# One barrier for all semaphores of a block, an earlier square in loading, and a smaller clear in the mixer

## The chip, the cores and the metric

The kernel runs on one core of a Trainium2 chip, with its five engines: TensorE (PE, with its weight loads as PEld), VectorE (DVE), ScalarE (ACT), GpSimd (POOL) and SyncE (SP), which here only issues DMAs and waits. The metric is the device time of one execution in microseconds. Inputs lie in HBM when it starts, and the output is there when it ends.

## The reference

A model of two layers on 32 sequences of 256 tokens with 128 features, 8192 tokens in all, in float32. Each of the eight parts below is added to its own input after a layer norm; `attn_a` of layer 0 is a pair of mamba scans (forward and backward), `attn_b` of layer 0 a recurrence over time, `ffn` a mixture of eight experts of which each token uses two.

```python
x = L0_attn_a_x
x = x + _L0_attn_a_ref(_layernorm(x, axis=-1), ...)   # two mamba scans
x = x + _L0_ffn_ref(_layernorm(x, axis=-1), ...)      # convolution, experts, RMS norm, feed-forward
x = x + _L0_attn_b_ref(_layernorm(x, axis=-1), ...)   # recurrence
x = x + _L0_ffn_ref(_layernorm(x, axis=-1), ...)
x = x + _L1_attn_a_ref(_layernorm(x, axis=-1), ...)   # local and latent attention
x = x + _L1_ffn_ref(_layernorm(x, axis=-1), ...)      # routed experts
x = x + _L1_attn_b_ref(_layernorm(x, axis=-1), ...)   # causal attention
x = x + _L1_ffn_ref(_layernorm(x, axis=-1), ...)
```

The part of layer 0's `ffn` that the third edit touches begins with a causal convolution of three taps over time, so every sequence needs two columns of zeros ahead of it:

```python
pad = (K - 1) * DIL
xc = jnp.transpose(x, (0, 2, 1))
xc = lax.conv_general_dilated(xc, dw_kernel, window_strides=(1,), padding=((pad, 0),), rhs_dilation=(DIL,), ...)
```

## The kernel before

The activations stay in SBUF through the whole program, features on the 128 partitions and tokens along the free axis, in two tensors `X` (the residual) and `U` (the working copy). Work goes by tiles of `T` = 512 tokens (two sequences), `NT` = 16 tiles. The code is written by hand, engine by engine: a stage opens a block, in which each engine has its own queue of instructions, and they wait for each other by semaphores. At the end of a block all engines meet in a barrier that the block itself writes.

The order of the stages is in `program` (line 3408): `enter` (loading and first layer norm), `mamba`, a small block `pairs_filled`, then for layer 0 `layer_norm`, `l0_moe` (the mixer), `rms_norm`, `l0_feed_forward`, the recurrence (`layer_norm`, `rnn`, `leave_recurrence`), again `l0_moe`, `rms_norm`, `l0_feed_forward`; for layer 1 two small blocks that issue loads of weights, `layer_norm`, a small block that waits for weights (`landed_in`, line 3424), `latent_attention`, `stacked_attention`, another such wait, `l1_ffn`, a small block with a load, `layer_norm`, a wait, `stacked_attention`, `l1_ffn`.

**Semaphores.** A stage gets its semaphores from `signals` (line 38). Each starts at `LEAD` = 64, so that waits of the kind "t - 1" are satisfied from the start. SP raises them one after another (line 42), then all engines meet (line 43). When the stage's context is left, GpSimd clears them (line 45) and all meet again (line 46). A stage that needs several groups (for example one semaphore for each of three buffers) calls `signals` once for each group, so it has as many pairs of barriers. `from_zero` (line 1482) is the same without the raise, for semaphores of indirect DMAs that start at zero; its barriers stand at 1485 and 1488.

**Loading.** `enter` (line 228) brings `X` in five chunks and forms, tile by tile: the mean over features by a matmul (L276), the centered tile in `U` (VectorE, L304), its square (GpSimd, L332), the variance by a matmul (L281), two logarithms and two exponentials (ScalarE, L359 to L366), the normed tile (VectorE, L309), its addition to `X` (GpSimd, L337) and the scaled `U` (VectorE, L314). The squares lie in two buffers, `sq[:, t % 2, :]`, so square t waits for the variance of tile t - 2. GpSimd's queue has, for every t, the square of tile t + 1 and then the addition of tile t; behind the additions of tiles 10 and 11 stands a product `conv_in` (L353) for the mamba stage.

**Mixer.** `l0_moe` (line 849) copies each tile of `U` into one of two padded tiles `upad` of 2 sequences x (2 + 256) columns (GpSimd, L889), and TensorE convolves it (L920). The copies write columns 2 and up; a memset at the start (L903) sets all of `upad` to zero and with it the two columns ahead of each sequence. The first copy waits for the memset. VectorE meanwhile sets another tile, `parts`, to zero (L1116).

Of the kernel before, what the change touches and what calls it, by code (L numbers as in the profile page):

```python
# [19 lines left out]
NT = TOK // T  # L20
LEAD = 64
# [12 lines left out]
PASSED = []  # L34


@contextmanager
def signals(nc, stage, *names):

    sems = [nc.alloc_semaphore(f"{stage}_{name}") for name in names]  # L40
    for sem in sems:
        nc.sync.sem_inc(sem, LEAD)
    nc.all_engine_barrier()
    yield sems
    nc.clear_and_free_semaphores(sems)
    nc.all_engine_barrier()
# [17 lines left out]
def layer_norm(nc, stage, mem, src, dst, affine=None, twice=False, residual=None, route=None, l0=None):  # L64
# [3 lines left out]
    with ExitStack() as ctx:  # L68
# [11 lines left out]
        block = ctx.enter_context(nc.Block())  # L80
# [147 lines left out]
def enter(nc, mem, X, U, x_in, loads):  # L228
# [3 lines left out]
    with ExitStack() as ctx:  # L232
# [12 lines left out]
        block = ctx.enter_context(nc.Block())  # L245
# [79 lines left out]
        @block.gpsimd  # L325
        def _(pool):
            def square(t):
                pool.wait_ge(centered, t + 1 + LEAD)
                pool.sem_inc(PASSED[0], 1)
                pool.wait_ge(var_ready, t - 1 + LEAD)  # L330
                pool.sem_inc(PASSED[0], 1)
                nc.gpsimd.tensor_tensor(sq[:, t % 2, :], U[:, cols(t)], U[:, cols(t)], ALU.mult).then_inc(squared, 1)  # L332

            def add(t):
                pool.wait_ge(normed_ready, t + 1 + LEAD)
                pool.sem_inc(PASSED[0], 1)
                nc.gpsimd.tensor_tensor(X[:, cols(t)], X[:, cols(t)], normed[:, t % 2, :], ALU.add).then_inc(added, 1)  # L337

            nc.gpsimd.memset(mem.empty[:, :], 0.0).then_inc(prepared, 1)
            square(0)  # L340
            for t in range(NT):
                if t + 1 < NT:
                    square(t + 1)
                add(t)
                if t == 10:
                    pool.wait_ge(taps_landed, 16 + LEAD)
                    pool.sem_inc(PASSED[0], 1)
                    pool.wait_ge(mamba_landed, 16 + LEAD)
# [36 lines left out]
def mamba(nc, mem, X, U):  # L385
# [14 lines left out]
    with ExitStack() as ctx:  # L400
# [26 lines left out]
        block = ctx.enter_context(nc.Block())  # L427
# [421 lines left out]
def l0_moe(nc, stage, mem, U):  # L849
# [7 lines left out]
    with ExitStack() as ctx:  # L857
# [19 lines left out]
        block = ctx.enter_context(nc.Block())  # L877
# [7 lines left out]
        def _(pool):  # L885
# [17 lines left out]
            nc.gpsimd.memset(upad[:, :, :, :], 0.0).then_inc(zeroed, 1)  # L903
# [245 lines left out]
def rms_norm(nc, stage, mem, U, weight):  # L1149

    with ExitStack() as ctx:
# [6 lines left out]
        block = ctx.enter_context(nc.Block())  # L1158
# [36 lines left out]
def l0_feed_forward(nc, stage, mem, X, U):  # L1195

    w = mem.w
    with ExitStack() as ctx:
# [4 lines left out]
        block = ctx.enter_context(nc.Block())  # L1203
# [55 lines left out]
def rnn(nc, mem, U, H, split):  # L1259

    w = mem.w
    with ExitStack() as ctx:
# [5 lines left out]
        block = ctx.enter_context(nc.Block())  # L1268
# [72 lines left out]
def leave_recurrence(nc, mem, X, U, H):  # L1341
# [6 lines left out]
    with ExitStack() as ctx:  # L1348
# [8 lines left out]
        block = ctx.enter_context(nc.Block())  # L1357
# [123 lines left out]
@contextmanager  # L1481
def from_zero(nc, stage, *names):

    sems = [nc.alloc_semaphore(f"{stage}_{name}") for name in names]
    nc.all_engine_barrier()
    yield sems
    nc.clear_and_free_semaphores(sems)
    nc.all_engine_barrier()


def pairs_filled(nc, mem):

    with nc.Block() as block:
        @block.sync
        def _(sp):
            sp.wait_ge(mem.filled, 16 * FILLS + LEAD)
# [740 lines left out]
def l1_ffn(nc, stage, mem, X, U, projection, bias, out=None):  # L2237
    with ExitStack() as ctx:
# [18 lines left out]
        block = ctx.enter_context(nc.Block())  # L2257
# [118 lines left out]
def stacked_attention(nc, stage, mem, U, rope, masks, seeds, valid=None, mix=None):  # L2376
# [6 lines left out]
    with ExitStack() as ctx:  # L2383
# [27 lines left out]
        block = ctx.enter_context(nc.Block())  # L2411
# [513 lines left out]
def latent_attention(nc, mem, U):  # L2925
# [6 lines left out]
    with ExitStack() as ctx:  # L2932
# [20 lines left out]
        block = ctx.enter_context(nc.Block())  # L2953
# [454 lines left out]
def program(nc, x_in, consts, consts16, packs, scratch, out):  # L3408

    with ExitStack() as ctx:  # L3410
# [13 lines left out]
        def landed_in(landed, count=16):  # L3424

            with nc.Block() as block:
# [5 lines left out]
        def weights(group, early=False):  # L3432

            uses.append(group)
            with ExitStack() as inner:
# [5 lines left out]
                with nc.Block() as block:  # L3441
# [90 lines left out]
```

## Time and profile before

| | us |
|---|---|
| median of 3 runs | 5618.39 |
| lowest and highest | 5615.66 and 5622.42 |
| the profiled execution | 5612.7 |
| its span, first to last instruction | 5610.9 |
| TensorE busy, share of the span | 4795.4, 85% |
| VectorE | 4215.8, 75% |
| GpSimd | 3273.0, 58% |
| ScalarE | 3087.8, 55% |
| mean granted TensorE clock, of 2.4 GHz | 0.947 |

The span is about 2 us less than the execution's time, since what the runtime does ahead of the first instruction and behind the last isn't in it. Busy time of an engine leaves out instructions that only wait, raise or clear a semaphore. In rows of a timeline the first column is the start in microseconds from the span's start, the second the time it took, and what stands in brackets is the idle time before it and what ended it. A row's `x2` counts instructions merged into one row. Engine names with a q behind them (POOLq, SPq) are the engine's sequencer: semaphores, drains and issues of DMAs.

### The profile page before, as it was taken

Reading aid. Unit: us, or ns where it says so; the run is one execution under the profiler, and the core shown is the slowest. Engines: PE = TensorE matmul, PEld = TensorE weight load, DVE = VectorE, ACT = ScalarE, POOL = GpSimd, SP = SyncE. Lnnn points to the kernel's source line nnn. Section 1 sums busy time; section 2 is a strip of 40 time slices with the busy share of each in tenths; the row PEclk is TensorE's granted clock in tenths of the full one; section 3 lists DMA queues with packets and bytes.
Section 4 is the critical chain, followed back from the end, with each engine's and each line's share of the span. In section 5 each row is a group of like instructions: output and inputs, shape, how many; then the busy total and the mean of one; then the engine's idle time right before and its main releaser. Section 6 shows DMA issues by size and latency. Waiting matters only on the chain. (4 is left out here: it accounts for less than half of the span.)

```text
span 5610.9 us, 80167 instructions
## 1 busy us (share of the span) xinstructions
PE 4795.4 (85%) x23963; PEld 2654.9 (47%) x24074; DVE 4215.8 (75%) x6665; ACT 3087.8 (55%) x5278; POOL 3273.0 (58%) x2333
## 2 busy tenths in 40 slices
PE   5888888989888897998887999976997799975997
PEld 2333333333333353445443555544885355543885
DVE  4999999999999685047765888866885566665885
ACT  5666666666666465245644778742332577752331
POOL 5988889898988453124433444445443555646343
PEclk8999999999999999999988999977997899997997
DMA  2233433432222000100002333203663343412665
GB/s 100 90 121 115 138 127 122 130 110 87 88 88 88 0 1 22 70 0 1 1 11 66 90 89 94 70 27 105 191 196 124 92 98 97 98 29 84 192 194 179
DMA packets 226591, 508.31 MB, mean 91 GB/s; under 512 B 32656, under 2 KB 90384, under 8 KB 214544
## 3 DMA queue, kind: packets, MB, share of 16 engines
q1 hardware_dynamic: 207056, 464.92, 27.2%
q0 software_dynamic: 18176, 37.79, 1.9%
q8 instruction: 189, 3.10, 0.2%
q14 instruction: 210, 1.72, 0.1%
q10 hardware_dynamic: 960, 0.79, 0.1%
HBM read 381.73 MB, written 121.63 MB: 90 GB/s over the span
## 5 line engine op out<-in xcount | busy, mean ns | idle before, releaser
L539 POOL TENSOR_TENSOR mamba_bu<-mamba_du,mamba_b_all 128x1024 f32<-128x1024 f32 x512 | 1198.0, 2360 | 172.6 <-PE psum L633 145.6
L811 DVE TENSOR_TENSOR_SCAN mamba_bu<-psum,mamba_bu 128x512 f32<-128x512 f32 x1024 | 1188.9, 1204 | 67.0 <-POOL mamba_bu L539 33.0
L633 PE MATMUL psum<-mamba_bu,consts 128*128 128x512 f32 x2048 | 961.1, 592 | 8.1 <-issue 4.9
L743 ACT ACTIVATE psum<-mamba_delta,A 128x510 f32<-128x510 f32 x1024 | 682.7, 683 | 373.9 <-DVE mamba_bu L811 360.6
L2035 POOL DMA_INDIRECT results<-ffn_moe_y_rows,ffn_moe_row_of x312 | 302.8, 970 | 484.5 <-DVE ffn_moe_y_rows L2192 409.0
L633 PEld LDWEIGHTS psum<-mamba_bu,consts 128*128 128x128 f32 x2048 | 391.4, 191 | 343.6 <-issue 325.5
L2127 ACT ACTIVATE ffn_moe_act<-ffn_moe_act 128x512 f32<-128x512 f32 x344 | 216.8, 630 | 609.9 <-DVE ffn_moe_act L2156 609.9
L817 DVE TENSOR_TENSOR mamba_bu<-mamba_bu,psum 128x1024 f32<-128x1024 f32 x448 | 536.0, 1196 | 2.7 <-PE psum L618 0.5
L2591 POOL TENSOR_TENSOR loc_q_bd<-loc_q_max,weights_l1a 128x512 fp32r<-128x512 f32 x256 | 275.1, 1104 | 361.6 <-DVE loc_q_max L2847 357.3
L2591 POOL TENSOR_TENSOR cau_q_bd<-cau_q_max,weights_l1b 128x512 fp32r<-128x512 f32 x256 | 258.5, 1043 | 240.5 <-DVE cau_q_max L2847 170.5
L2838 DVE TENSOR_REDUCE cau_top<-psum 128x2 f32<-128x512 f32 (+1 forms) x384 | 258.4, 691 | 183.2 <-PE psum L2661 165.7
L2658 PE MATMUL psum<-consts 128*128 128x256 bf16 (+1 forms) x1024 | 273.4, 308 | 78.8 <-DVE cau_top L2838 34.3
L2838 DVE TENSOR_REDUCE loc_top<-psum 128x2 f32<-128x512 f32 (+1 forms) x384 | 261.0, 686 | 93.4 <-PE psum L2661 83.5
L2251 POOL DMA_INDIRECT pairs<-ffn_sent,ffn_slots x256 | 253.9, 992 | 131.8 <-issue 75.6
L2077 PEld LDWEIGHTS psum<-ffn_moe_w_down,ffn_moe_act 128*128 128x128 f32 x2496 | 320.3, 191 | 19.4
L2077 PE MATMUL psum<-ffn_moe_w_down,ffn_moe_act 128*128 128x128 f32 x2496 | 328.0, 275 | 0.0
L618 PE MATMUL psum<-mamba_parts,consts 128*128 128x512 bf16 x384 | 148.0, 385 | 204.9 <-DVE mamba_bu L817 204.9
L2156 DVE TENSOR_SCALAR ffn_moe_act<-psum 128x512 f32<-128x512 f32 x344 | 237.0, 689 | 109.8 <-PE psum L2046 109.7
L2755 ACT ACTIVATE psum<-consts 128x512 f32<-128x512 bf16 x508 | 305.7, 602 | 16.2
L2044 PE MATMUL psum<-ffn_moe_x,ffn_moe_w_gu 128*128 128x512 f32 x624 | 276.2, 443 | 2.9 <-DVE ffn_moe_x L2151 2.9
L2752 ACT ACTIVATE loc_powers<-psum 128x512 f32<-128x512 f32 x384 | 226.9, 592 | 89.4 <-PE psum L2687 82.4
L618 PEld LDWEIGHTS psum<-mamba_parts,consts 128*128 128x128 bf16 x448 | 43.1, 96 | 477.9 <-DVE mamba_bu L817 341.1
(444 smaller groups left out, 11259.0 us busy)
## 6 DMA issues: line engine op xcount, KB each, us to landing
mamba_b_all<-b_rows SPq DMA_DIRECT2D x256, 512.0 KB, 4.4
ffn_moe_w_gu<-gate_up_parts SPq DMA_DIRECT2D x78, 1024.0 KB, 5.3
pairs<-empty_rows SPq DMA_DIRECT2D x16, 2112.0 KB, 10.4
ffn_moe_got<-pairs SPq DMA_DIRECT2D x78, 264.0 KB, 3.0
ffn_moe_w_down<-in_l_moe SPq DMA_DIRECT2D x78, 256.0 KB, 2.7
mamba_c_rows<-b_rows SPq DMA_DIRECT2D x32, 512.0 KB
qk_rows<-loc_qk SPq DMA_DIRECT2D x16, 1024.0 KB, 8.2
ffn_moe_back<-results SPq DMA_DIRECT2D x32, 512.0 KB, 4.8
```

Of the source, the lines that this page charges most:

```text
L539: nc.gpsimd.tensor_tensor(bu[:, J % BU, :, :], du[:, q % 2, :, :], b, ALU.mult).then_inc(bu_ready, 1)
L633: last = nc.tensor.matmul(ysum[:, h, :], mem.ident, bu[:, J % BU, h, :], start=False, stop=(n == NST - 1), skip_group_check=True)
L743: nc.scalar.activation(by_seq(dA[i % DECAYS])[:, :, 1:S], by_seq(delta[:, q % 2, h, :])[:, :, 1:S], ACT.Exp, scale=mem.A[:, q % 2, h * NST ...
L811: nc.vector.tensor_tensor_scan(bu[:, J % BU, h, :], dA[i % DECAYS], bu[:, J % BU, h, :], 0.0, ALU.mult, ALU.add).then_inc(scanned, 1)
L817: nc.vector.tensor_tensor(bu[:, J % BU, :, :], bu[:, J % BU, :, :], c_bc.unsqueeze(1).to_broadcast([D, 2, T]), ALU.mult).then_inc(weighed_ ...
L2035: nc.gpsimd.indirect_dma_start(results, bass.IndirectOffsetOnAxis(row_of[:, b % RING, s:s + 1], 0), y_rows[:, b % RING, s, :], None).then_ ...
L2044: nc.tensor.matmul(to, weights[0], x[:, i % 2, 0, :], start=True, stop=False)
L2077: last = nc.tensor.matmul(mem.bank[4 + i % 2][:, s * D:(s + 1) * D], act[:, g % 4, s * 128:(s + 1) * 128], w_down[:, i % HELD, c * D:(c + ...
L2591: last = nc.gpsimd.tensor_tensor(q_bd[:, s % 2, g, :, :], q_max[:, s % 2, g, :].unsqueeze(1).to_broadcast([128, GH, 128]), w["quarter"].un ...
L2658: nc.tensor.matmul(to[:, :, c * 128:(c + 1) * 128], mem.ident16, mask.unsqueeze(1).to_broadcast([128, n, 128]), start=(m == 0), stop=False ...
L2755: nc.scalar.activation(mem.bank[T_BANK[number % 2]].rearrange("p (h q) -> p h q", h=GH), t_seeds[number + 2].unsqueeze(1).to_broadcast([12 ...
L2838: nc.vector.tensor_reduce(top[:, s % 2, MAX_ROW + g + 32 * i:MAX_ROW + g + 32 * (i + n - 1) + 1:32], mem.bank[S_BANK[number % 2]].rearrang ...
```

## The change

Three edits.

`signals` no longer writes anything into the program when a group is asked for or given back: it notes new semaphores in `FRESH` and ended ones in `ENDED`. A new function `begin`, called in place of `nc.Block()` by every stage, writes the increments of all fresh semaphores, dealt in turn to the queues of SP, ScalarE, VectorE and TensorE, has GpSimd clear all ended ones, and writes one barrier. `from_zero` has no barriers of its own either. At the end of the program stands one last clear with a barrier. The barrier at a block's end, which the block writes, stays.

In `enter`, GpSimd forms the squares of tiles 0 and 1 first, and then for every t the square of tile t + 2 ahead of the addition of tile t.

In `l0_moe`, the memset covers only the columns 0 and 1 of each padded sequence.

```diff
 PASSED = []
+FRESH = []
+ENDED = []
 
 @contextmanager
 def signals(nc, stage, *names):
 
     sems = [nc.alloc_semaphore(f"{stage}_{name}") for name in names]
-    for sem in sems:
-        nc.sync.sem_inc(sem, LEAD)
+    FRESH.extend(sems)
+    yield sems
+    ENDED.extend(sems)
+
+
+def clear_ended(nc):
+
+    if ENDED:
+        nc.clear_and_free_semaphores(list(ENDED))
+        ENDED.clear()
+
+
+def begin(nc):
+
+    engines = (nc.sync, nc.scalar, nc.vector, nc.tensor)
+    for i, sem in enumerate(FRESH):
+        engines[i % 4].sem_inc(sem, LEAD)
+    FRESH.clear()
+    clear_ended(nc)
     nc.all_engine_barrier()
-    yield sems
-    nc.clear_and_free_semaphores(sems)
-    nc.all_engine_barrier()
+    return nc.Block()
...
-        block = ctx.enter_context(nc.Block())
+        block = ctx.enter_context(begin(nc))
...
             nc.gpsimd.memset(mem.empty[:, :], 0.0).then_inc(prepared, 1)
             square(0)
+            square(1)
             for t in range(NT):
-                if t + 1 < NT:
-                    square(t + 1)
+                if t + 2 < NT:
+                    square(t + 2)
                 add(t)
...
-            nc.gpsimd.memset(upad[:, :, :, :], 0.0).then_inc(zeroed, 1)
+            nc.gpsimd.memset(upad[:, :, :, 0:2], 0.0).then_inc(zeroed, 1)
...
 def from_zero(nc, stage, *names):
 
     sems = [nc.alloc_semaphore(f"{stage}_{name}") for name in names]
-    nc.all_engine_barrier()
     yield sems
-    nc.clear_and_free_semaphores(sems)
-    nc.all_engine_barrier()
+    ENDED.extend(sems)
...
 def program(nc, x_in, consts, consts16, packs, scratch, out):
 
+    FRESH.clear()
+    ENDED.clear()
+    whole_program(nc, x_in, consts, consts16, packs, scratch, out)
+    clear_ended(nc)
+    nc.all_engine_barrier()
+
+
+def whole_program(nc, x_in, consts, consts16, packs, scratch, out):
+
...
-                with nc.Block() as block:
+                with begin(nc) as block:
```

All blocks are opened by `begin` afterwards, the three small ones of `program` and `pairs_filled` among them. There are 26 of them, and one barrier at the end of the program. Counted in the changed code, the 419 increments go to SP (117), ScalarE (105), VectorE (99) and TensorE (98), and GpSimd has 72 clears, each of one range of neighbouring semaphores, where it had 54. The instructions that compute are the same on every engine, and in the same order on all but GpSimd.

GpSimd's queue at the start of loading, before (the line numbers are those of each kernel; the squares are at L332 before and L349 after, the additions at L337 and L354):

```order
L339 MEMSET empty_rows 128x264
L332 ISA
L332 TENSOR_TENSOR enter_sq<-U 128x512 x2
L337 TENSOR_TENSOR X<-X,enter_normed 128x512
L332 TENSOR_TENSOR enter_sq<-U 128x512
L337 TENSOR_TENSOR X<-X,enter_normed 128x512
```

and now:

```order
L356 MEMSET empty_rows 128x264
L349 ISA
L349 TENSOR_TENSOR enter_sq<-U 128x512 x3
L354 TENSOR_TENSOR X<-X,enter_normed 128x512
L349 TENSOR_TENSOR enter_sq<-U 128x512
L354 TENSOR_TENSOR X<-X,enter_normed 128x512
```

Three squares stand ahead of the first addition where two stood, and every later square is ahead of one more addition than before.

GpSimd's queue from the last squares of loading over the boundary to the mamba stage, before (ISA at L45 are clears, the branches lead out of one block and into the next):

```order
L332 TENSOR_TENSOR enter_sq<-U 128x512
L337 TENSOR_TENSOR X<-X,enter_normed 128x512
L332 TENSOR_TENSOR enter_sq<-U 128x512
L337 TENSOR_TENSOR X<-X,enter_normed 128x512 x2
L232 UNCONDITIONAL_BRANCH
L45 ISA x2
L485 UNCONDITIONAL_BRANCH
L487 MEMSET mamba_xpad 128x1036
```

and now:

```order
L354 TENSOR_TENSOR X<-X,enter_normed 128x512
L349 TENSOR_TENSOR enter_sq<-U 128x512
L354 TENSOR_TENSOR X<-X,enter_normed 128x512 x3
L249 UNCONDITIONAL_BRANCH
L51 ISA
L503 UNCONDITIONAL_BRANCH
L505 MEMSET mamba_xpad 128x1036
```

Three additions end the stage where two did. Two clears, each with a barrier behind it, have become one; barriers and increments aren't shown in these lists.

## Rows read from the trace of the kernel before

**Rows 1.** The head of the page.

```profile
span 5610.9 us, 80167 instructions
```

**Rows 2.** Busy time by stretches: stretch and length, engines' busy, clock, DMA; the last sums 20.

```profile
69.32:73.11 3.79, 0.00 (x0) 0.00 (x0) 0.00 (x0) 0.00 (x0) 0.00 (x0) 0.50 0.01 2
...
3678.65:3687.73 9.08, 0.00 (x0) 0.00 (x0) 0.00 (x0) 0.00 (x0) 0.00 (x0) 0.50 0.00 0
...
sum 68.79, PE 0.00 PEld 0.00 DVE 0.00 ACT 0.00 POOL 0.00; mean PE 0.00 PEld 0.00 DVE 0.00 ACT 0.00 POOL 0.00
```

**Rows 3.** Line 42: count, ns min/median/max, first and last start; whole, then 70.2 to 71.65.

```profile
L42 SPq EVENT_SEMAPHORE  x419: 17/17/17, 0.7 to 4972.6; - x140
...
L42 SPq EVENT_SEMAPHORE  x23: 17/17/17, 70.3 to 71.6; - x23
```

**Rows 4.** The same view of lines 43, 46, 45, 1485 and 1488.

```profile
L43 POOLq DRAIN  x50: 34/34/41, 0.7 to 4972.4; - x50
...
L43 DVEq EVENT_SEMAPHORE  x50: 21/21/21, 1.0 to 4972.8; - x50
L43 PEldq EVENT_SEMAPHORE  x50: 51/51/51, 1.0 to 4972.8; - x50
...
L46 POOLq DRAIN  x50: 34/34/40, 69.5 to 5610.3; - x50
...
L45 POOLq EVENT_SEMAPHORE_RANGE_CLEAR  x50: 44/46/178, 69.4 to 5610.2; - x50
...
L1485 POOLq DRAIN  x4: 34/34/34, 3682.0 to 4972.1; - x4
...
L1488 POOLq DRAIN  x4: 34/37/40, 4317.4 to 5609.7; - x4
```

**Rows 5.** Timeline of loading, 27 to 33.3 us.

```profile
27.03 1.04 POOL L332 TENSOR_TENSOR enter_sq<-U 128x512 f32<-128x512 f32 x1
...
28.13 1.12 PE L281 MATMUL psum<-enter_sq,consts 128*128 128x512 f32 x2 [1.93 <-POOL enter_sq L332]
...
29.09 1.02 PE L276 MATMUL psum<-X,consts 128*128 128x512 f32 x2
...
29.29 0.69 ACT L359 ACTIVATE enter_log<-psum,consts 128x512 f32<-128x512 f32 x1 [1.64 <-PE psum L281]
...
31.08 0.69 DVE L309 TENSOR_TENSOR enter_normed<-U,psum 128x512 f32<-128x512 f32 x1 [1.97 <-ACT psum L363]
...
31.52 0.69 ACT L359 ACTIVATE enter_log<-psum,consts 128x512 f32<-128x512 f32 x1
...
31.95 1.28 POOL L337 TENSOR_TENSOR X<-X,enter_normed 128x512 f32<-128x512 f32 x1 [1.64 <-DVE enter_normed L309]
...
32.34 0.68 DVE L304 TENSOR_TENSOR U<-X,psum 128x512 f32<-128x512 f32 x1
...
33.18 1.05 POOL L332 TENSOR_TENSOR enter_sq<-U 128x512 f32<-128x512 f32 x1
```

**Rows 6.** Source lines 332, 337 and 353 in GpSimd's queue.

```profile
L332 POOL TENSOR_TENSOR enter_sq<-U x16: 1034/1041/1049, 10.3 to 61.5; 128x512 f32<-128x512 f32 x16
...
L337 POOL TENSOR_TENSOR X<-X,enter_normed x16: 1258/1272/1278, 15.5 to 67.4; 128x512 f32<-128x512 f32 x16
...
L353 POOL TENSOR_TENSOR conv_in<-weights_taps,weights_mamba x2: 1996/2168/2341, 48.9 to 53.4; 128x1024 f32<-128x1024 f32 x2
```

**Rows 7.** Timeline at the first mixer's start, and a small memset at 4973 us.

```profile
1907.39 0.96 POOL L903 MEMSET ffn_moe_upad<- 128x1032 f32 x1 [3.35 <-POOLq L43]
1908.32 3.47 DVE L1116 MEMSET ffn_moe_parts<- 128x4096 uint32 x1 [3.33 <-PEq L43]
1908.56 1.17 POOL L889 COPY ffn_moe_upad<-U 128x512 f32<-128x512 f32 x2 [0.21 <-POOL ffn_moe_upad L903]
...
4973.00 0.10 POOL L1651 MEMSET ffn_front_ones<- 128x8 f32 x1
```

**Rows 8.** Busy time by stretches in the mamba stage (columns as in rows 2).

```profile
92.00:117.00 25.00, 12.17 (x17) 4.17 (x17) 10.78 (x10) 13.24 (x19) 19.06 (x9) 0.59 0.41 147
...
217.00:317.00 100.00, 90.93 (x216) 37.32 (x218) 96.63 (x86) 66.38 (x95) 88.66 (x41) 1.00 0.26 91
```

More of the change, by code:

```diff
@@ L244, in enter @@
         x_landed = ctx.enter_context(signals(nc, "enter_x", *[str(c) for c in range(len(X_CHUNKS))]))
-        block = ctx.enter_context(nc.Block())
+        block = ctx.enter_context(begin(nc))
         gamma = w["gamma_a"]
@@ L426, in mamba @@
         c_landed = ctx.enter_context(signals(nc, "mamba_c_landed", *"01"))
-        block = ctx.enter_context(nc.Block())
+        block = ctx.enter_context(begin(nc))
         def front(q):
@@ L876, in l0_moe @@
              "turned", "rows", "x_high", "x", "ye", "expert", "spread", "weighed", "paired", "summed", "out", "out_read"))
-        block = ctx.enter_context(nc.Block())
+        block = ctx.enter_context(begin(nc))
         rev = mem.const["rev"].unsqueeze(1).to_broadcast([128, CB, NE])
@@ L1157, in rms_norm @@
             nc, stage, "squared", "var", "log", "rstd", "scaled"))
-        block = ctx.enter_context(nc.Block())
+        block = ctx.enter_context(begin(nc))
         @block.gpsimd
@@ L1202, in l0_feed_forward @@
             nc, stage, "down", "g", "up", "branch", "added"))
-        block = ctx.enter_context(nc.Block())
+        block = ctx.enter_context(begin(nc))
         @block.tensor
@@ L1267, in rnn @@
         split.allocate(ctx)
-        block = ctx.enter_context(nc.Block())
+        block = ctx.enter_context(begin(nc))
         by_time = U[:, :].rearrange("p (b t) -> p t b", b=NSEQ)
@@ L1356, in leave_recurrence @@
              "mean_x", "x_centered", "x_squared", "var_x", "x_logged", "rstd_x", "x_scaled"))
-        block = ctx.enter_context(nc.Block())
+        block = ctx.enter_context(begin(nc))
         def over_tiles(*steps):
@@ L2256, in l1_ffn @@
         moe = l1_experts(nc, ctx, stage + "_moe", mem, X, U, plan, front, out)
-        block = ctx.enter_context(nc.Block())
+        block = ctx.enter_context(begin(nc))
         @block.sync
@@ L2410, in stacked_attention @@
         heads_out = [mix.both[:, i, 0, :] for i in range(2)] if mix is not None else [sb("heads_out%d" % i, D)[:, :] for i in range(2)]
-        block = ctx.enter_context(nc.Block())
+        block = ctx.enter_context(begin(nc))
         S_BANK, T_BANK, O_BANK = (0, 1), (2, 3), (4, 6)
@@ L2952, in latent_attention @@
         kept = ctx.enter_context(signals(nc, "lat_kept", *"01"))
-        block = ctx.enter_context(nc.Block())
+        block = ctx.enter_context(begin(nc))
         T_BANK = (3, 4)
@@ L3424, in landed_in @@
         def landed_in(landed, count=16):
-            with nc.Block() as block:
+            with begin(nc) as block:
                 @block.sync
@@ L3440, in weights @@
                 (landed,) = inner.enter_context(signals(nc, "load_%s%d" % (group, len(uses)), "landed"))
-                with nc.Block() as block:
+                with begin(nc) as block:
                     @block.sync
```

## The prediction

> **What bounds the kernel now.** I read the page's head first: a span of 5610.9 us [rows 1], and the profiled execution's own time of 5612.7 us lies 1.8 us around it. Then I asked what the change can touch, since the chain that ended last belongs to the last expert stage, which keeps its instructions. The stages run one after another, each in a block that all engines leave together, so between two stages nobody works. The view of busy time by stretches shows this: I laid one stretch over each of the 20 places where only the lines of `signals`, `from_zero` and their barriers run. In all 20 every engine's busy column is 0.00, and they add up to 68.79 us [rows 2]. That is 1.2% of the span, and none of it is hidden. The largest is ahead of the first expert stage, 9.08 us; the one between loading and the mamba stage is 3.79 us.
>
> What they consist of, by the rows of the source lines: 419 increments of line 42, all on SP, 17 ns each but, by first and last start, (71.6 - 70.3) / 22 = 0.059 us apart [rows 3]. That is 419 x 0.0585 = 24.5 us in which four engines wait for SP. (I use 0.0585, since the ends are rounded.) And barriers: 50 at line 43, 50 at line 46, and four each at 1485 and 1488, 108 in all, with 54 clears among them on GpSimd [rows 4]. In the stretches lie also 7 exits of small blocks with nothing but a wait or a weights' DMA, which stay. I put them at 0.4 us each, and 0.4 us for each of the three DMA issues in them, 4.0 us together. Then 68.8 - 24.5 - 4.0 = 40.3 us are left for 108 barriers and the clears in them: 0.37 us each.
>
> **The change part by part. Boundaries.** After the change each of 27 places where a block begins or the program ends has one barrier: 81 fewer, 81 x 0.37 = 30.0 us. The 419 increments are dealt to four queues, and a barrier waits for the longest. SP gets 117 of them, TensorE 98. At SP's spacing the longest queues take 117 x 0.0585 = 6.8 us instead of 24.5, 17.7 us less. But an increment on another engine is not in the trace. A barrier's semaphore instruction lasts 17 ns on SP, 21 on VectorE and 51 on TensorE [rows 3, 4]. So TensorE's spacing is bounded by SP's 0.0585 from below and by three times that, 0.175, from above. I take 0.0585 + 0.034 (the longer instruction) = 0.093, near the lower end, since 34 ns is what differs: 98 x 0.093 = 9.1 us, 2.3 more than SP's; the upper end is 17.2 us, 10 more. Clears go up from 54 to 72, since semaphores that end out of order are no longer one range. One lasts 0.04 to 0.18 us [rows 4], with the drain ahead of it I put it at 0.1. Beside 6 to 14 increments they cost nothing; where up to seven stand beside two increments or none (nine places, 42 clears) they are on the path, some 4 us. Boundaries: 30.0 + 17.7 - 2.3 - 4 = 41 us. Bounds: 33 (TensorE at 0.175) and 45 (at 0.0585, with most clears hidden). Nothing that was hidden behind these stretches is uncovered, apart from weights' transfers issued a stage ahead, which a microsecond or two doesn't bring near.
>
> **Loading.** Today GpSimd does square(t+1) and then add(t), and add(t) closes a loop over two tiles. It reads so [rows 5]: square at 27.03 (1.04), TensorE's variance at 28.13 (1.12 with both passes), ScalarE from 29.29, VectorE's product at 31.08, the addition at 31.95, and only then, at 33.18, the next but one square. 6.15 us for two tiles, 3.08 each, and no engine is full. With square(t+2) ahead of add(t), the square no longer waits for the addition of its own loop. It waits for the variance of tile t, which has read the buffer, and that is long past. What is late next is GpSimd's work itself: the addition starts 1.23 before the next square, and a square's pitch is about 1.0, 2.23 us per tile. ScalarE comes as close: 31.52 - 29.29 = 2.23. VectorE needs 1.26 from product to centering and another 0.7, 1.95. TensorE at the high clock needs 1.12 + 1.02 = 2.14. The remaining loop goes over three tiles: product, centering (1.26 later), square (0.84 later), and 4.05 from square to product, 6.15 / 3 = 2.05, under 2.23. So 2.25 us per tile. The two `conv_in` products (2.34 and 2.00 us) [rows 6], which stand in the same queue, add their full 4.3.
>
> From the first addition at 15.5 to the start of the last square, GpSimd then has 13 additions and 12 squares: 13 x 1.23 + 12 x 1.0 + 4.3 = 32.3, which ends at 47.8; I add 2 us for waits on ScalarE while tiles 2 to 5 catch up after the input's landing. 49.8 against 61.5 [rows 6] is 11.7 us; I take 12, since the last variances ran in a stretch of low clock and might not now. Bounds: below, 0 to 3 us if TensorE is at 1.2 GHz for much of it (its 2.14 per tile would double past today's 3.08); above, 13.7, if GpSimd never idles.
>
> **Mixer.** The memset of 128x1032 takes 0.96 us, and the first copy into the same tile waits for it [rows 7]. Now it is 8 elements in each partition: a memset of 128x8 took 0.10 us. The path gains 0.85 us in each of two mixers, 1.7 us. VectorE's memset of 3.47 us began at 1908.32, just as GpSimd's ended, so it starts earlier too; the copies ran inside it at 0.6 us each, undisturbed, and do so still.
>
> The Trainium skill ("SBUF — State Buffer", section "SBUF: two separate sides") says that VectorE in a two-port mode and GpSimd share a port pair by an exclusive lock: whoever starts first keeps it for its whole instruction. VectorE's wait for GpSimd's memset fits this; GpSimd's copies inside VectorE's memset do not. By the rule taken in full, a mixer in which VectorE comes first would lose VectorE's memset instead of gaining.
>
> **The sum.** 41 + 12 + 1.7 = 54.7 us, from 5612.7 to 5558.0 for an execution like the profiled one. The median of the runs shown is 5.7 above it, so the forecast is 5564 us.
>
> **The rivals.**
> 1. Increments are dear on the other queues. For: TensorE's semaphore instruction is three times SP's. Against: the spacing is more than the duration already on SP. Boundaries give 33: 5572 us.
> 2. Loading stays at its pace, because TensorE falls to 1.2 GHz during the two long `conv_in` products, or ScalarE and GpSimd stagger. For: 2.23, 2.23 and 2.14 leave no slack. Against: a denser TensorE has shorter pauses than today's 2 us. Loading gives 1: 5575 us.
> 3. In the mixers VectorE's memset starts ahead of GpSimd's small memset or shuts out the copy behind it: 3.47 lost instead of 0.85 gained, twice. For: VectorE did wait for GpSimd's memset [rows 7]. Against: the order of the two starts isn't changed, and the copies ran inside. 5564 + 2 x 4.3 = 5573 us.
> 4. The other side: the mamba stage doesn't come up to full clock. Between 92 and 117 us the granted clock was 0.59, then 1.00 for whole stretches with TensorE 91% busy [rows 8]. At 1.2 GHz a microsecond does about 0.55 of such work and loses 0.45. If its start lies so that the low clock stays on for 120 us longer than now, the 54 us are gone, and beyond that the kernel is slower, say 5630 us. Against: at 91% busy the clock stayed up throughout.
> 5. More than forecast: shorter pauses also spare stretches of low clock behind boundaries: 5553 us.
>
> That the barriers aren't really fewer is no rival: the changed code has one at each `begin` and one at its end.
>
> **How the numbers follow.** Forecast 0.60; rival 1, 0.13; 2, 0.12; 3, 0.07; 4, 0.03; 5, 0.05. The range reaches from rival 5 with some microseconds of scatter below, 5550, past rivals 1, 2 and 3, and to two of them together, 5586. A measurement of this kernel tells about 0.2% from no change, 11 us. Cases 1, 2, 3, 5 and the forecast are all over 30 us faster; with something left for cases not thought of, faster 0.95, same 0.02, slower 0.03.
>
> **What would show it.** The stretches between stages should add up to 27 or 28 us instead of 68.8, with increments on four queues; on TensorE their spacing tells rival 1 from the forecast. The boundary after loading should take some 1.0 us instead of 3.79. GpSimd's last square in loading should begin 12 us earlier relative to its first, with squares and additions 2.2 us apart by tile; a pace near 3 means rival 2. The first convolution of each mixer should start some 0.85 us sooner after the barrier; if GpSimd's copy waits for VectorE's memset, rival 3 holds. Wrong altogether would be a time above 5586 with these stretches gone: then the clock or a transfer took it back in a stage whose code is the same.

## The result and the profile after

| | before | after |
|---|---|---|
| median, us | 5620.41 (4 runs) | 5560.57 (4 runs, 5557.73 to 5574.2) |
| ratio | | 0.9901 [0.989, 0.9913] |
| the profiled execution, us | 5612.7 | 5557.73 |
| its span, us | 5610.9 | 5555.9 |
| instructions in the trace | 80167 | 79423 |

The kernel became 1.0% faster. The median lies 3.4 us under the forecast of 5564, and the profiled executions differ by 55.0 us where the sum said 54.7. That the sum is so close is luck, since its errors cancel: the boundaries gave 32.8 us and not 41, the two mixer stages 4.0 where 1.7 were forecast, and the stages whose code is the same 6.4 where I had put nothing.

**Boundaries.** The same view as [rows 2]: one stretch over each of the 20 places between stages, of the changed kernel (length; busy time of PE, PEld, DVE, ACT and POOL; granted clock, DMA share, GB/s), with the one behind loading and the one ahead of the first expert stage.

```profile
56.45:57.89 1.44, 0.00 (x0) 0.00 (x0) 0.00 (x0) 0.00 (x0) 0.00 (x0) 0.68 0.00 0
...
3641.27:3645.69 4.42, 0.00 (x0) 0.00 (x0) 0.00 (x0) 0.00 (x0) 0.00 (x0) 0.50 0.01 2
...
sum 36.02, PE 0.00 PEld 0.00 DVE 0.00 ACT 0.00 POOL 0.00; mean PE 0.00 PEld 0.00 DVE 0.00 ACT 0.00 POOL 0.00
```

3.79 us became 1.44, 9.08 became 4.42, and 68.79 us became 36.02: 32.8 us gained. What that is made of is seen in the rows of the source lines (count, ns min/median/max, first and last start), as [rows 3, 4] of before. L59 is the increment in `begin`, L51 the clear, L62 the barrier. The second group of L59 is the boundary behind loading alone, the third the one ahead of the first expert stage.

```profile
L59 SPq EVENT_SEMAPHORE  x117: 17/17/17, 0.7 to 4920.5; - x117
L59 PEldq EVENT_SEMAPHORE  x98: 51/51/51, 0.8 to 4921.3; - x98
...
L51 POOLq EVENT_SEMAPHORE_RANGE_CLEAR  x72: 44/46/240, 56.6 to 5555.4; - x72
...
L62 POOLq DRAIN  x26: 34/40/116, 0.7 to 4920.4; - x26
...
L59 SPq EVENT_SEMAPHORE  x8: 17/17/17, 56.5 to 56.9; - x8
L59 ACTq EVENT_SEMAPHORE  x7: 17/17/17, 56.5 to 56.9; - x7
L59 DVEq EVENT_SEMAPHORE  x7: 21/21/21, 56.5 to 57.1; - x7
L59 PEldq EVENT_SEMAPHORE  x7: 51/51/51, 56.6 to 57.5; - x7
...
L62 PEldq DRAIN  x1: 13/13/13, 57.7 to 57.7; - x1
...
L59 SPq EVENT_SEMAPHORE  x14: 17/17/17, 3643.4 to 3644.1; - x14
...
L59 PEldq EVENT_SEMAPHORE  x13: 51/51/51, 3643.5 to 3645.3; - x13
```

TensorE has as many increments as the others and is done last: its seven start from 56.6 to 57.5, (57.5 - 56.6) / 6 = 0.15 us apart. The single instructions of the trace start at 56.602, 56.751, 56.902 and so on to 57.506, 0.151 us apart; VectorE's are 0.092 apart, ScalarE's 0.067, SP's 0.0585. SP starts its last at 56.9 and then waits 0.8 us for TensorE, whose drain (the first instruction of the barrier in each queue) starts last of the five, at 57.7. Ahead of the first expert stage it is the same with 13 or 14 on each queue: TensorE's are (3645.3 - 3643.5) / 12 = 0.15 apart, and it starts its last 1.2 us behind SP's.

**Loading.** The timeline of the changed kernel in the stretch of [rows 5] (start, time, engine, line, operation; in brackets the idle time before and what ended it), and the rows of its squares, additions and `conv_in` products, as [rows 6].

```profile
26.57 1.05 POOL L349 TENSOR_TENSOR enter_sq<-U 128x512 f32<-128x512 f32 x1
...
27.57 1.28 POOL L354 TENSOR_TENSOR X<-X,enter_normed 128x512 f32<-128x512 f32 x1
...
28.80 1.05 POOL L349 TENSOR_TENSOR enter_sq<-U 128x512 f32<-128x512 f32 x1
...
29.79 1.27 POOL L354 TENSOR_TENSOR X<-X,enter_normed 128x512 f32<-128x512 f32 x1
...
31.02 1.04 POOL L349 TENSOR_TENSOR enter_sq<-U 128x512 f32<-128x512 f32 x1
...
L349 POOL TENSOR_TENSOR enter_sq<-U x16: 1028/1039/1050, 8.9 to 48.6; 128x512 f32<-128x512 f32 x16
...
L371 POOL TENSOR_TENSOR conv_in<-weights_taps,weights_mamba x2: 1986/2168/2350, 39.9 to 44.5; 128x1024 f32<-128x1024 f32 x2
```

No row of GpSimd in this stretch has a bracket: it never idles there, and the squares are 2.23 us apart where they were 3.08. The last starts at 48.6 instead of 61.5. The stage takes 54.45 us instead of 66.20.

**Mixer.** The timeline of the changed kernel at its first mixer, as [rows 7].

```profile
1888.64 0.11 POOL L921 MEMSET ffn_moe_upad<- 128x8 f32 x1 [2.50 <-POOLq L62]
1888.96 1.16 POOL L907 COPY ffn_moe_upad<-U 128x512 f32<-128x512 f32 x2 [0.21 <-POOL ffn_moe_upad L921]
1889.57 3.47 DVE L1134 MEMSET ffn_moe_parts<- 128x4096 uint32 x1 [2.48 <-PEq L62]
```

The copy starts 0.32 us behind the memset's start instead of 1.17. VectorE's memset starts 0.93 us behind it, exactly as before (1907.39 and 1908.32).

### The profile page after: what moved, and what is told of

Its sections match the earlier page's. It is cut to its first block and busy times, and to the rows that moved or that the text cites. A ratio compares the mean times of both kernels' runs of the same rounds, so it can differ in the third digit from the quotient of the medians.

```text
span 5555.9 us, 79423 instructions
## 1 busy us (share of the span) xinstructions
PE 4805.1 (86%) x24074; PEld 2652.4 (48%) x24074; DVE 4214.6 (76%) x6665; ACT 3086.3 (56%) x5278; POOL 3267.4 (59%) x2333
## 5 line engine op out<-in xcount | busy, mean ns | idle before, releaser
L636 PE MATMUL psum<-mamba_parts,consts 128*128 128x512 bf16 x448 | 172.6, 385 | 206.2 <-DVE mamba_bu L835 206.2
```

## The experiments

In all of them "boundaries" is the sum of those 20 stretches and "the stages" is the rest of the span. The ratio is to runs of the kernel before that were made beside them, with its 95% interval. Where the expectations weigh two theories, each letter holds for that run alone.

**The loading edit alone** (`e1_loading`), on the kernel before:

```diff
             square(0)
+            square(1)
             for t in range(NT):
-                if t + 1 < NT:
-                    square(t + 1)
+                if t + 2 < NT:
+                    square(t + 2)
```

> The kernel before with the loading edit alone (squares two tiles ahead). Forecast's step: the last square of loading moves from 51.2 us behind the first (61.5 - 10.3) to about 39.7, squares and additions 2.23 us apart, and the whole time falls by 12 us to a ratio of 0.998. The rival (the profile of the changed kernel owes its 11.75 us in loading to the earlier start and its place against the clock's stretches, not to the order of squares) expects a pace near 3.07 and less than 5 us. Boundaries and mixers stay as they were: 68.8 us in the 20 stretches.

5605.14 against 5615.16 us, 0.9982 [0.9973, 0.9991]: 10.0 us. Busy time by stretches of the loading stage, of the kernel before and of this one:

```profile
3.12:69.32 66.20, 39.84 (x72) 14.61 (x72) 31.44 (x48) 39.63 (x74) 40.81 (x35) 0.89 0.31 123
```

```profile
3.12:58.53 55.41, 39.72 (x72) 14.13 (x72) 31.35 (x48) 38.86 (x74) 40.64 (x35) 0.91 0.38 147
```

All engines are busy for as long as before, within 0.8 us, and the stage is 10.8 us shorter. The last square starts 41.0 us behind the first instead of 51.2. The gain stands by itself.

**The mixer edit alone** (`e2_mixer`):

```diff
-            nc.gpsimd.memset(upad[:, :, :, :], 0.0).then_inc(zeroed, 1)
+            nc.gpsimd.memset(upad[:, :, :, 0:2], 0.0).then_inc(zeroed, 1)
```

> The kernel before with the smaller memset alone. Step of the forecast: 0.85 us in each mixer, 1.7 us in all, too little to be timed; in the profile the first copy starts 0.33 us behind the barrier's release instead of 1.2. If the 4.0 us that the two mixer stages fell in the changed kernel's profile belong to the memset, both stages (218.8 and 216.8 us) fall by 1.5 to 3 us each here; if they belong to where the low clock falls, each falls by 0.85 plus or minus what such a stretch moves, independent of the changed kernel's pattern. VectorE's memset: if it waits for GpSimd's port it starts about 0.15 us behind the release now that GpSimd's is 0.1 us long; if it is late for a reason of its own it starts 0.99 us behind the release as in both mixers before.

5616.51 against 5615.16 us, 1.0003 [0.9994, 1.0012]: nothing that can be measured. The two mixers by stretches (the trace lacks some records of matmuls, so x820 and x832 are the same work), first of the kernel before, then of this one:

```profile
1907.38:2126.17 218.79, 202.83 (x820) 119.80 (x832) 175.38 (x313) 127.54 (x189) 114.78 (x97) 0.96 0.00 1
2530.07:2746.90 216.83, 200.14 (x820) 118.19 (x832) 175.18 (x313) 127.53 (x189) 114.76 (x97) 0.97 0.00 1
```

```profile
1913.19:2129.14 215.95, 200.78 (x832) 118.14 (x832) 175.32 (x313) 127.54 (x189) 113.96 (x97) 0.97 0.00 1
2532.54:2751.05 218.51, 203.23 (x832) 119.23 (x832) 175.40 (x313) 127.55 (x189) 113.86 (x97) 0.96 0.00 1
```

One mixer is 2.84 us shorter, the other 1.68 longer. Each time TensorE's busy time goes with it and the granted clock the other way, 0.97 in the short ones and 0.96 in the long ones; VectorE, ScalarE and GpSimd have the same busy time. The edit itself does what was forecast: the first convolution (L920) starts 1909.22 - 1907.38 = 1.84 us into the stage before, and 0.99 here, 0.85 sooner. It can't be told from where the low clock falls. The timeline of this kernel at the start:

```profile
1913.20 0.11 POOL L903 MEMSET ffn_moe_upad<- 128x8 f32 x1 [3.36 <-POOLq L43]
1913.52 1.17 POOL L889 COPY ffn_moe_upad<-U 128x512 f32<-128x512 f32 x2 [0.21 <-POOL ffn_moe_upad L903]
1914.13 3.47 DVE L1116 MEMSET ffn_moe_parts<- 128x4096 uint32 x1 [3.33 <-PEq L43]
```

VectorE's memset comes 0.93 us behind GpSimd's, whether that lasts 0.96 or 0.11. So it never waited for GpSimd, and my reading of [rows 7] falls. What it spends the time on no run shows.

**The boundaries alone** (`e3_bounds`, and once more as `e3_again`): the changed kernel with the two edits above undone.

> The changed kernel without its loading and mixer edits: boundaries alone. If the sum of parts holds, the 20 stretches take 36 us instead of 68.8 as in the changed kernel, and the time falls by 33 us (ratio 0.9942), plus or minus the low clock's luck in the other stages, which was 6 us in the changed kernel's profile. If shorter pauses spare low clock by themselves (rival 5 of the prediction), it falls by 39 us or more (0.993) again in the same stages.

> The same kernel as e3_bounds, once more, on the same chip as the next run. Its stretches sum to 36.0 us. Theory A (the parts simply add, and what is left is where low clock happens to fall): the ratio moves by some thousandths from 0.9943 toward 0.993, and the stages whose code is the same differ from the first profile by steps of up to 5 us in either direction. Theory B (the loading edit and the boundaries gain more together than apart): it repeats 0.994, some 13 us above what the changed kernel's time less the loading's 10 to 12 us gives (5571 us).

5580.48 and 5581.24 us, 0.9943 [0.993, 0.9957] and 0.9949 [0.9936, 0.9963]. The boundaries sum to 36.0 both times, 32.8 less than before. The medians fell by 5615.16 - 5580.48 = 34.7 and 5613.93 - 5581.24 = 32.7 us. The stages sum to 5542.7 and 5535.1 us against 5542.1 of the kernel before. So rival 5, that shorter pauses spare low clock, has nothing for it in the first and at most 7 us in the second. The time repeated, as theory B of `e3_again` had it; but the reason that B gives is not shown by that (below).

**All increments on SP** (`e4_one_queue` and `e4_again`), everything else as changed:

```diff
-    engines = (nc.sync, nc.scalar, nc.vector, nc.tensor)
-    for i, sem in enumerate(FRESH):
-        engines[i % 4].sem_inc(sem, LEAD)
+    for sem in FRESH:
+        nc.sync.sem_inc(sem, LEAD)
```

> The changed kernel, but all 419 increments on SP again; one barrier for each block stays. By the changed kernel's profile TensorE's increments are 0.151 us apart, so its 98 held the barriers for about 14.8 us; with all on SP it is 419 x 0.0585 = 24.5 us. Expected against the changed kernel: about 9 us more in the stretches (45 us instead of 36), time 5570 us. If the dealing over four queues was worth what the prediction put on it (15.4 us), the stretches take 51 us. If barriers alone made the gain, they stay at 36.

> The same kernel as e4_one_queue, once more. Its stretches sum to 44.3 us, 8.3 more than the changed kernel's. Theory A (scatter): its median is nearer 8 us than 20 us above the changed kernel's 5560, so about 5568, ratio about 0.992. Theory B (dealing over queues also saves low clock in the stages): 5580 us again, ratio 0.994.

5581.23 and 5578.48 us, 0.994 [0.9927, 0.9954] and 0.9932 [0.9918, 0.9945]. The boundaries sum to 44.3 us. This splits the gain: 68.8 - 44.3 = 24.5 us come from fewer barriers (the added clears counted in), and 44.3 - 36.0 = 8.3 from the four queues. The medians, though, are 18 to 21 us above the changed kernel's 5560.57, not 8. That is what theory B of `e4_again` had, but nothing here shows its reason, that dealing over queues saves low clock in the stages: a shift of 1 us moved the stages as much (`e7_shift`, below). Against the kernel before, the parts add: 24.5 us of boundaries and 10.0 of loading are 34.5, and 33.9 and 35.4 were measured.

**Increments by their price** (`e5_by_price`). The next increment goes to the queue that would be done first, at the spacings measured above:

```diff
+    queues = [[60, 58, nc.sync], [76, 67, nc.scalar], [95, 92, nc.vector], [180, 151, nc.tensor]]
+    for sem in FRESH:
+        queue = min(queues, key=lambda q: q[0] + q[1])
+        queue[2].sem_inc(sem, LEAD)
+        queue[0] += queue[1]
```

> The changed kernel, with the increments dealt by what one costs on its queue in the changed kernel's profile: 0.058 us on SP, 0.067 on ScalarE, 0.092 on VectorE, 0.151 on TensorE, so that TensorE gets about a tenth of them. If TensorE's queue is what the barriers wait for, the longest queue falls from 98 x 0.151 = 14.8 us to about 150 x 0.0585 = 8.8, and the stretches from 36.0 to 30 or 31 us. If something else holds them (GpSimd's clears), they fall by less than 3 us. Time 5 us lower at best.

5555.22 us, 0.9904 [0.9889, 0.9919], beside 5559.48 of the changed kernel in the same comparison, with overlapping intervals. The rows of its increments:

```profile
L60 SPq EVENT_SEMAPHORE  x160: 17/17/17, 0.7 to 4916.0; - x160
L60 ACTq EVENT_SEMAPHORE  x131: 17/17/17, 0.7 to 4916.1; - x131
L60 DVEq EVENT_SEMAPHORE  x90: 21/21/21, 0.8 to 4916.0; - x90
L60 PEldq EVENT_SEMAPHORE  x38: 51/51/51, 0.8 to 4915.9; - x38
```

The boundaries sum to 30.2 us. Taking 60 of 98 increments from TensorE gains 5.8 us, and the forecast had missed 8.2. This shows that TensorE's spacing was the term that was wrong.

**Clears only where many increments cover them** (`e6_late_clears`): `begin` clears only if it has at least 12 increments, other ended semaphores wait for a later one.

```diff
+    many = len(FRESH) >= 12
     FRESH.clear()
-    clear_ended(nc)
+    if many:
+        clear_ended(nc)
```

> The changed kernel, but GpSimd clears only at boundaries at which 12 or more semaphores are raised, where the clears stand beside increments; ended semaphores wait until then. The prediction put 4 us on 42 clears that stand on the path. If so, the stretches fall from 36.0 to about 32, above all behind both mixers (0.87 and 1.38 us) and ahead of the waits for weights (3.17, 4.42 and 3.05). If clears are hidden already, they stay at 36.

5553.31 us, 0.9896 [0.988, 0.9911]. The boundaries sum to 31.6, 4.4 less than the changed kernel's, with 56 clears instead of 72. The forecast had put 4 us on uncovered clears, and that held.

**The `conv_in` products on VectorE** (`e9_conv_dve`): behind tiles 5 and 8 of VectorE's queue, out of GpSimd's.

> The changed kernel, with the two conv_in products of loading moved from GpSimd's queue (2.35 and 1.99 us) to VectorE's, behind tiles 5 and 8. If GpSimd's queue is the bound of loading after the change, as the prediction has it, its 4.3 us leave the path, VectorE's two products of about 1.1 us come in beside VectorE's slack of 0.28 us per tile, and the pause of TensorE that came before the low clock at 43 us is gone: loading falls from 54.45 to about 50 us. If ScalarE or TensorE is the bound, it stays at 53 or more. Everything else as in the changed kernel, ratio 0.991.

5560.84 us, 0.9905 [0.989, 0.992], the same as the changed kernel. Loading takes 53.88 us, at a granted clock of 1.00, where 54.45 less GpSimd's 4.34 would be 50.1: 3.8 us are missing. The timeline at the two products:

```profile
29.22 1.28 POOL L360 TENSOR_TENSOR X<-X,enter_normed 128x512 f32<-128x512 f32 x1
...
29.35 2.23 DVE L346 TENSOR_TENSOR conv_in<-weights_taps,weights_mamba 128x1024 f32<-128x1024 f32 x1
...
32.45 1.04 POOL L355 TENSOR_TENSOR enter_sq<-U 128x512 f32<-128x512 f32 x1 [1.95 <-DVE U L321]
...
37.76 1.26 DVE L346 TENSOR_TENSOR conv_in<-weights_taps,weights_mamba 128x1024 f32<-128x1024 f32 x1
...
37.89 2.26 POOL L360 TENSOR_TENSOR X<-X,enter_normed 128x512 f32<-128x512 f32 x1
```

The two operations held each other up. The first product comes 0.13 us behind the start of GpSimd's addition and takes 2.23 us, 0.97 longer than the second; the addition keeps its 1.28. The second comes 0.13 us ahead of an addition, and this time it is the addition that takes 2.26, 0.98 longer. The one that starts first runs at its own pace, and the other takes about as much longer as that one still has to run. The first product also holds up the centering, and GpSimd idles for 1.95 us. With the 0.98, that is 2.9 us. Another 1.65 were lost before: the square that starts at 22.12 in the changed kernel starts at 23.77 here, since the second square already came at 12.62 instead of 10.71; why, no run shows. At the end 0.9 came back, from the last square to the end of the stage, where the last tiles ran at full clock. Together that is 3.6 of the 3.8 us that are missing. The Trainium skill ("SBUF — State Buffer", section "SBUF: two separate sides") says that VectorE with two inputs in SBUF and a GpSimd operation that reads SBUF share a port pair by an exclusive lock, held for the whole instruction. The trace agrees, with 0.97 and 0.98 us.

**Both edits of the boundaries** (`e10_deal_late`): `e5_by_price` and `e6_late_clears` together.

> The changed kernel with two more edits of its boundaries: increments dealt by each queue's price (SP 0.0585, ScalarE 0.067, VectorE 0.092, TensorE 0.151 us), and ended semaphores cleared only at a boundary with at least 12 increments. If both gains stand beside each other, the stretches sum to 36.0 - 5.8 - 4.4 = 25.8 us, and the kernel takes about 5548 us. If they share a gain (fewer increments on the longest queue leave a clear uncovered again), the stretches sum to 27 to 30 us.

The boundaries sum to 26.3 us, so the two gains stand beside each other (25.8 expected). The median is 5554.51, 0.99 [0.9885, 0.9915]. By the boundaries it is the shortest of all versions, by the median it isn't told apart from `e5_by_price` and `e6_late_clears`. It is under the kernel before. It is 5 us under the changed kernel too, but the two intervals overlap.

**The same kernel again, and 1 us later** (`after_again`, `e7_shift`). The second has 29 more increments on SP ahead of the first block:

```diff
         PASSED[:] = [nc.alloc_semaphore("waits_passed")]
+        for _ in range(29):
+            nc.sync.sem_inc(PASSED[0], 1)
```

> The changed kernel once more. In its first profile the stages outside loading and the mixers came out 6.4 us shorter, with the same code and 50 us less of low clock (541 instead of 591 us). If that was where the low clock happened to fall, a new profile shows those stages with another distribution, sum near 5530 instead of 5519.9 us, the same 36.0 us in the stretches between stages, and a median near before minus 33 (boundaries), 12 (loading) and 1 to 2 (mixers), a ratio of 0.9915 to 0.992. If shorter pauses bring it for good, the stages stay at 5520 and the ratio at 0.990.

> The changed kernel with 29 more increments on SP ahead of its first block, 29 x 0.0585 = 1.7 us: nothing else changes, every stage only begins 1.7 us later. Theory A (how long TensorE's low clock lasts in a stage hangs on where the stage lies in time): stages whose code is the same move by steps of 1 to 5 us, as rnn (212.2 in the changed kernel, 217.1 in the one with all increments on SP), ff2 (38.2 and 40.0) and lat (147.5 and 152.3), the stretches sum to 37.7 us, and the median moves by something other than 1.7 us, up to some 20 (5560 to 5580). Theory B (the 5520 us of the stages belong to the edits themselves, not to where the stages lie): the stages repeat those of the changed kernel within 1 us each, the mamba and lat stages aside, which took two values in its two profiles, and the median is 5562 us.

The changed kernel again: 5559.48 us (5556.69 to 5578.0), 0.9911 [0.9896, 0.9926]. With the shift: 5568.73 (5560.67 to 5580.67), 0.991 [0.9896, 0.9923]. The two ratios are the same, though the medians lie 9 us apart. The start grew by 1.0 us and not by 1.7, since TensorE was the longest queue there, so the boundaries sum to 37.0. Neither theory holds as written. I show the mamba, recurrence, feed-forward, latent and local attention stages by stretches, first of the changed kernel, then of the shifted one.

```profile
57.89:1851.76 1793.87, 1562.53 (x3712) 636.25 (x3712) 1697.98 (x1505) 1146.48 (x1634) 1564.15 (x705) 0.99 0.31 105
2207.23:2419.38 212.15, 204.41 (x1056) 97.57 (x1056) 11.23 (x17) 60.73 (x264) 27.96 (x18) 0.98 0.16 61
2743.62:2781.82 38.20, 31.29 (x64) 11.91 (x64) 22.99 (x32) 20.38 (x24) 0.00 (x0) 0.96 0.00 0
2824.05:2976.33 152.28, 135.75 (x1064) 75.04 (x1064) 102.72 (x202) 78.02 (x152) 66.00 (x66) 0.90 0.04 8
2978.23:3641.27 663.04, 582.36 (x5314) 339.96 (x5314) 516.36 (x1026) 495.60 (x1056) 283.97 (x260) 0.96 0.33 85
```

```profile
58.93:1860.51 1801.58, 1571.15 (x3712) 639.42 (x3712) 1698.31 (x1505) 1146.81 (x1634) 1565.11 (x705) 0.99 0.31 105
2217.32:2429.43 212.11, 204.36 (x1056) 97.52 (x1056) 10.68 (x17) 60.88 (x264) 28.08 (x18) 0.98 0.16 61
2753.64:2791.84 38.20, 31.26 (x64) 11.91 (x64) 22.98 (x32) 20.39 (x24) 0.00 (x0) 0.96 0.00 0
2833.99:2986.25 152.26, 135.76 (x1064) 75.03 (x1064) 102.75 (x202) 78.15 (x152) 66.07 (x66) 0.90 0.03 8
2988.15:3658.34 670.19, 580.13 (x5314) 338.48 (x5314) 516.42 (x1026) 495.53 (x1056) 284.14 (x260) 0.96 0.34 84
```

Three stages repeat within 0.04 us, although they begin 10 us later. The mamba stage takes 7.7 us more and local attention 7.2 more, with the same instructions and, within 1 us, the same busy time on VectorE, ScalarE and GpSimd. They do so for different reasons. In the mamba stage TensorE is busy 8.6 us longer, and the granted clock shows it: over the 47 us from 107 us on it was 1.00 in the changed kernel, over those from 108 us on it was 0.89 in the shifted one. In local attention TensorE is busy 2.2 us less and the mean clock is 0.96 in both. There the first engines wait for transfers, first in the changed kernel and then in the shifted one:

```profile
3000.95 0.61 PE L2674 MATMUL psum<-consts 128*128 128x512 bf16 x1 [0.86 <-DMA loc_k_bd<-qk_rows]
...
3009.94 0.69 ACT L2762 ACTIVATE loc_qk<-psum,weights_l1a 128x512 fp32r<-128x512 f32 x1 [12.82 <-DMA qk_rows<-loc_qk]
```

```profile
3014.24 0.61 PE L2674 MATMUL psum<-consts 128*128 128x512 bf16 x1 [4.22 <-DMA loc_k_bd<-qk_rows]
...
3028.80 0.69 ACT L2762 ACTIVATE loc_qk<-psum,weights_l1a 128x512 fp32r<-128x512 f32 x1 [21.75 <-DMA qk_rows<-loc_qk]
```

ScalarE goes on 3009.94 - 2978.23 = 31.71 us into the stage in the first and 3028.80 - 2988.15 = 40.65 us into it in the second, 8.9 us later. So not all of the scatter is TensorE's clock. Why these transfers came later no run shows.

The stages as a whole sum to 5519.9 us in the first profile, 5523.4 in the second (`after_again`), and 5541.8 in the shifted one, which was profiled in the slowest of its five executions. Other stages have two or three levels. The recurrence and this feed-forward took the same one, within 0.8 us, in both executions of each kernel that was profiled twice; latent attention (152.3 and 147.5 us) and the mamba stage (1793.9 and 1798.9) did not, in the changed kernel. Here are the recurrence, the feed-forward and the latent attention of the kernel with all increments on SP:

```profile
2217.30:2434.41 217.11, 208.76 (x1056) 101.08 (x1056) 10.00 (x17) 60.88 (x264) 28.30 (x18) 0.95 0.15 59
2764.06:2804.12 40.06, 33.95 (x64) 12.92 (x64) 22.98 (x32) 20.50 (x24) 0.00 (x0) 0.88 0.00 0
2845.98:2999.16 153.18, 136.43 (x1064) 75.27 (x1064) 102.73 (x202) 78.14 (x152) 66.09 (x66) 0.90 0.03 8
```

In `e4_again` they took 217.21, 40.09 and 153.21. Beside the changed kernel's rows above, the recurrence went from 212.15 to 217.11 us and the clock in it from 0.98 to 0.95, the feed-forward from 38.20 to 40.06 and the clock from 0.96 to 0.88; TensorE was busy 4.4 and 2.7 us longer.

## Why the prediction was right, and where it was not

- **Boundaries, the term that was mis-sized.** Forecast 41 us with bounds of 33 and 45; 32.8 measured, just below the low bound. The step that failed is "I take 0.0585 + 0.034 (the longer instruction) = 0.093" for TensorE's spacing. That 34 ns is what differs in duration was no reason for the spacing: it is 0.151 us, and VectorE's, whose instruction lasts only 4 ns longer than SP's, is 0.092 where SP's is 0.0585. So the 98 increments cost 98 x 0.151 = 14.8 us and not 9.1, 5.7 of the 8.2 that are missing. Rival 1 described this, and its condition held in the main: three times SP's spacing was its upper end, and 2.6 times was measured. In the kernel with all increments on SP, 44.3 - 24.5 = 19.8 us remain for barriers, clears and the rest, where my terms give 68.8 - 24.5 - 30.0 + 4 = 18.3: another 1.5, which no run divides further. The last 1 us or so fits the late start of TensorE's queue, which the sum didn't have: its first increment starts 0.1 us behind SP's (56.6 and 56.5, 3643.5 and 3643.4), and in 15 boundaries, where its drain is the last, that adds up to 1.6 us. The steps on barriers and clears stood to within that 1.5 us, and that nothing was hidden stood too.
- **Loading, right.** 12 us forecast, 11.75 in the profile, 10.8 alone. The pace of 2.23 us by GpSimd's queue, the 4.3 us for the products in it, and the catching up at the start came as worked out. In part of it TensorE ran at half clock: two passes took 2.07 us behind a pause of 2.55 us, where they take 1.12. That comes behind the first `conv_in` product and didn't hold the pace before it; rival 2 did not occur. How much the stage still varies is seen in `after_again`, 55.99 us at a clock of 0.88.
- **Mixer, right in size, wrong in one reading.** The first convolution starts 0.85 us sooner in each, as worked out, but that is not to be seen in the time. VectorE's memset doesn't wait for GpSimd's, so what spoke for rival 3 was a misreading. It did not occur. The rule on the port pair, which I weighed there, doesn't bear on this memset; it does bear on a product of two inputs in SBUF (`e9_conv_dve`).
- **The stages whose code is the same, put at nothing.** Without loading and the two mixers they took 5040.3 us before and 5033.8 after in the first pair of profiles: 6.4 us for nothing edited. With the mixers' 2.3 us too much it covered the boundaries' error. The sum put this at nothing without a reason, and `e7_shift` shows the size of what it left out: the same stages took 22 us more in its profile, and the executions of one kernel lie over 20 us apart (5556.69 to 5578.0).
- **The clock at the start of mamba, rival 4.** Its 120 us did not occur. The stage took 1793.87 us, against 1793.93 before. A small form of it did later: 1798.9 us in `after_again` and 1801.6 in `e7_shift`, with more low clock in the first 100 us of the stage.
- **What stays open.** Alone, the three edits gave 10.0, -1.4 and 34.7 (32.7 the second time) us, together 41 to 43. The whole gave 54.4 beside the same runs as its repetition, and 59.8 in the first comparison. What the 11 us and more between are isn't shown. The intervals of the ratios are 5 to 8 us wide to each side, so together they can hold much of it. In the profiles the stages that nobody edited take 5033.8 and 5033.6 us in the changed kernel, and 5040.8 and 5033.0 with the boundaries alone: 7 us between two of them, nothing between the others. And the shifted kernel came back 9 us higher for 1.0 us of work. So I can't say whether the combination earns anything or its stages merely lie well in time. The kernels with all increments on SP, 18 to 21 us slower where 8.3 are explained, lie badly in the same sense: they lose 5.0 us in the recurrence and 1.9 in the feed-forward, both times. They have the loading edit and one barrier for each block too, and no gain beyond the sum of their parts; so theory B of `e3_again`, that these two gain more together than apart, doesn't hold there.

## What to carry to other kernels

Between stages, where no engine works, count the instructions of each queue and price them by the engine they stand on: one barrier instead of several and increments dealt by price came straight off the span here. The price has to be read from the starts of two instructions in a row, not from the length of one: with spacings read so, the next sums came to within a microsecond of the rows (`e4_one_queue`, `e5_by_price`, `e10_deal_late`). Where two engines alternate in a loop, moving an operation ahead of the one that closes the loop can bring the pace down to that of the fullest queue, as it did in loading, and that can be added up beforehand. The mixers' 1.7 us could be shown in a trace but not in a median; loading's 10 us, 0.18%, showed in the median of 11 runs. A forecast that the unedited stages cost the same should carry their scatter, here 10 to 20 us.

## What the runs showed of the hardware that I had not expected

- An increment of a semaphore that stands by itself in a queue takes 0.0585 us on SP, 0.067 on ScalarE, 0.092 on VectorE and 0.151 on TensorE, from start to start, while the rows give 17, 17, 21 and 51 ns for one.
- VectorE's first memset in a mixer started 0.93 us behind GpSimd's, in both mixers of two kernels and the first of the changed one; in the changed kernel's second mixer, 1.31 us (2500.12 and 2501.43). No run shows why.
- A product with two inputs in SBUF on VectorE and an addition on GpSimd held each other up for 0.97 and 0.98 us, the one that began second each time, while GpSimd's copies ran undisturbed, 0.6 us each, inside VectorE's memset of 3.47 us.
- Some stages with the same instructions take one of a few times, some 1 to 6 us apart (the feed-forward 38 or 40, latent attention 147.5, 152.3 or 153.2, the recurrence mostly 212 or 217, once 214.4). Some of them repeat in a kernel's next execution and some don't, and another kernel whose stages are the same may have others. Local attention took between 658.6 and 670.2 us; 8.9 us of that, between two kernels, were waits for transfers at its start and not TensorE's clock.
